# Sorted experts of a two-layer graph network: weights fetched in the routing stage, transposed hidden product, results scattered to node order, merge by plain loads

### What is the reference?

```python
def _L0_ffn_ref(x, router_w, router_b, W1, b1, W2, b2):      # E = 32, H = 64
    idx = jnp.argmax(xf @ router_w.T + router_b, axis=-1)
    h = jax.nn.relu(jnp.einsum('nd,ndh->nh', xf, W1[idx]) + b1[idx])
    return jax.nn.relu(jnp.einsum('nh,nhd->nd', h, W2[idx]) + b2[idx])

def _L1_ffn_ref(x, gate_w, gate_b, W1, b1, W2, b2):          # E = 8, H = 512
    probs = jax.nn.softmax(xf @ gate_w + gate_b, axis=-1)
    top2_vals, top2_idx = jax.lax.top_k(probs, 2)
    # sum over the two choices: weight * (gelu(x @ W1[e] + b1[e]) @ W2[e] + b2[e])

x = x + _L0_ffn_ref(_layernorm(x))      # end of layer 0
x = x + _L1_ffn_ref(_layernorm(x))      # end of layer 1
```

### What was edited?

The weights W1, b1 and W2 (and b2 in layer 0) get buffers of their own, and their loads and the clearing of the sorted buffer are issued at the start of `route_phase`. The scattered rows carry a 257th value, the number of the node's row in an output buffer in node order (offset by 256 spare rows for the padding). In `experts_phase` the first product has the weights of the step's expert as the stationary operand, copied by VectorE to a fixed place, and the tokens as the moving one: the middle units come out on the partitions, the bias enters with the activation, and the transpose back is gone. In layer 0 b2 is a 65th row of W2 against a row of ones; in layer 1 it is loaded into XN at the start of `experts_phase`. The results are scattered to node order by indirect DMA from GpSimd. `merge_phase` loads them five tiles at a time by plain DMA, and the output's stores go from SyncE's queue to ScalarE's, five tiles each.

```diff
+XE = D + 1
+TRASH = 2 * P
+def expert_weights(sp, g, w, layer, cfg, fw):
+    HR, HC = fw.HR, fw.HC
+    for c in (0, 1):
+        sp.dma_start(fw.W1[:, :, c, :], w1[:, c * P:(c + 1) * P, :].rearrange("e p h -> p e h")).then_inc(g.s_ffw, 16)
+    for c in range(HC):
+        sp.dma_start(fw.B1[:, :, c], b1[:, c * HR:(c + 1) * HR].rearrange("e p -> p e"),
+                     allow_slow_non_contiguous=True).then_inc(g.s_ffw, 16)
+        sp.dma_start(fw.W2[0:HR, c, :, :], w2[:, c * HR:(c + 1) * HR, :].rearrange("e p d -> p e d")).then_inc(g.s_ffw, 16)
+    if not layer:
+        sp.dma_start(fw.W2[HR:HR + 1, 0, :, :].rearrange("p e d -> p (e d)"),
+                     b2.rearrange("e d -> (e d)").partition_broadcast(1)).then_inc(g.s_ffw, 16)
...
 # route_phase
             def _(sp):
...
+                expert_weights(sp, g, w, layer, cfg, fw)
+                sp.wait_ge(s_z, 1)
+                for k in range(0, cfg.steps, 4):
+                    m = min(4, cfg.steps - k)
+                    sp.dma_start(flat(g.xe, k * P * XE, [m * XE, P], [1, m * XE]), g.zeros[:, 0:m * XE]).then_inc(g.s_zero, 16)
...
 # sort_phase
-            @block.sync
-            def _(sp):
-                sp.wait_ge(s_z, 1)
-                for k in range(0, STEPS_E, 4):
-                    m = min(4, STEPS_E - k)
-                    sp.dma_start(flat(g.xe, k * P * D, [m * D, P], [1, m * D]), g.zeros[:, 0:m * D]).then_inc(s_zero, 16)
...
+                    if j % T == 0:
+                        pool.wait_ge(s_id, j // T + 1)
                     pool.indirect_dma_start(
-                        out=flat(g.xe, 0, [D, STEPS_E * P], [1, D]),
+                        out=flat(g.xe, 0, [XE, STEPS_E * P], [1, XE]),
                         out_offset=bass.IndirectOffsetOnAxis(ap=g.rowi[:, j:j + 1], axis=0),
-                        in_=cut(XROWS, (j % T) * RW, [1, D]), in_offset=None).then_inc(s_sc, 16)
+                        in_=cut(XROWS, (j % T) * RW, [1, XE]), in_offset=None).then_inc(s_sc, 16)
...
+                dve.tensor_copy(cut(XROWS, D, [RW, T]), TOKEN[:, :]).then_inc(s_id, 1)
...
+                for k in range(1, TOP):
+                    dve.wait_ge(s_sc, 16 * k * T)
+                    number = cut(XROWS, D, [RW, T])
+                    dve.tensor_scalar(out=number, in0=number, scalar1=float(NP), scalar2=None, op0=ALU.add).then_inc(s_id, 1)
...
 # experts_phase: ScalarE
+                        act.wait_ge(s_h, done(k))
+                        act.wait_ge(s_wr, done(k))
+                        act.wait_ge(s_y, done(k - 2))
+                        for m in range(HC):
+                            last = act.activation(HT[0:HR, u, m * P:(m + 1) * P], ph[0:HR, u, m * P:(m + 1) * P],
+                                                  ACT.Gelu if layer else ACT.Relu, bias=BR[:, u, m:m + 1])
...
 # experts_phase: GpSimd
+                        pool.wait_ge(s_ix, done(k))
+                        pool.wait_ge(s_yo, done(k))
+                        pool.indirect_dma_start(
+                            out=flat(g.ye, 0, [D, ROWS], [1, D]),
+                            out_offset=bass.IndirectOffsetOnAxis(ap=IX[:, u:u + 1], axis=0),
+                            in_=YO[:, u, :], in_offset=None).then_inc(s_o[u], 16)
...
 # experts_phase: VectorE
+                dve.wait_ge(g.s_ffw, NWT)
+                def inputs(i, ex):
+                        dve.wait_ge(s_h, done(k - 2))
+                        dve.wait_ge(s_ht, done(k - 2))
+                        dve.tensor_copy(WR[:, u, :, :], cut(fw.W1, e * (2 * HID), [1, 2 * HID]).rearrange(
+                            "p (c h) -> p c h", c=2))
+                        dve.tensor_copy(BR[:, u, :], cut(fw.B1, e * HC, [1, HC])).then_inc(s_wr, 1)
+                        dve.wait_ge(s_xp, done(k))
+                        dve.tensor_copy(cut(NO, k, [1, 1]), XI[:, u, D:XE]).then_inc(s_no, 1)
+                        dve.tensor_copy(XT[:, u, :], px[:, u, 0:D]).then_inc(s_xt, 1)
+                def outputs(i, ex, again=True):
+                        if again:
+                            dve.wait_ge(s_o[u], 16 * i)
+                        dve.wait_ge(s_no, done(k))
+                        dve.tensor_tensor(out=IX[:, u:u + 1], in0=cut(NO, k, [1, 1]), in1=TR[:, u:u + 1],
+                                          op=ALU.max).then_inc(s_ix, 1)
                         dve.wait_ge(s_y, done(k))
...
+                with dve.Fori(2, TURNS - 1) as i:
+                    ex = of_steps(mybir.EngineType.DVE, i * 2 - 2, 6)
+                    inputs(i + 1, ex[4:6])
                     outputs(i - 1, ex[0:2])
-                    turned(i)
...
 # experts_phase: TensorE
-                        for c in (0, 1):
-                            last = pe.matmul(ph[:, u, 0:HID], XT[:, u, c * P:(c + 1) * P],
-                                             cut(g.XN, e * HID + W1 + c * NE * HID, [1, HID]), start=c == 0, stop=c == 1)
+                        pe.wait_ge(s_wr, done(k))
                         pe.wait_ge(s_xt, done(k))
+                        pe.wait_ge(s_ht, done(k - 2))
+                        for m in range(HC):
+                            for c in (0, 1):
+                                last = pe.matmul(ph[0:HR, u, m * P:(m + 1) * P], WR[:, u, c, m * HR:(m + 1) * HR],
+                                                 XT[:, u, c * P:(c + 1) * P], start=c == 0, stop=c == 1)
...
-                    hidden(i, ex[2:4])
                     inputs(i + 1)
-                    outputs(i - 1, ex[0:2])
-                    turned(i)
+                    hidden(i)
+                    outputs(i - 1, ex)
...
 # merge_phase
-                    pool.indirect_dma_start(
-                        out=Y[:, q % RING, :], out_offset=None, in_=flat(g.ye, 0, [D, cfg.steps * P], [1, D]),
-                        in_offset=bass.IndirectOffsetOnAxis(ap=g.rowi[:, j:j + 1], axis=0)).then_inc(s_g[q % RING], 16)
+                for m in range(GROUPS):            # 10 groups of 5 tiles, two buffers
+                    if m >= 2:
+                        sp.wait_ge(s_add, (m - 1) * G * TOP)
+                    for k in range(TOP):
+                        sp.dma_start(Y[:, m % 2, k, :, :], flat(g.ye, (TRASH + k * NP + m * G * P) * D, [D, P], [P * D, G], [1, D])
+                                     ).then_inc(s_l[m % 2], 16)
```

More of the change, by code:

```diff
@@ L1448, in _, with route_phase @@
                 dve.wait_ge(s_add, done(T // G - 1))
-def route_phase(nc, g, w, layer, cfg):
+XE = D + 1
+TRASH = 2 * P
+def expert_weights(sp, g, w, layer, cfg, fw):
+    w1, b1, w2, b2 = ((w.L0_ffn_W1, w.L0_ffn_b1, w.L0_ffn_W2, w.L0_ffn_b2) if layer == 0 else
+                      (w.L1_ffn_W1, w.L1_ffn_b1, w.L1_ffn_W2, w.L1_ffn_b2))
+    HR, HC = fw.HR, fw.HC
[8 more added lines that the diff above has]
+                     b2.rearrange("e d -> (e d)").partition_broadcast(1)).then_inc(g.s_ffw, 16)
+def route_phase(nc, g, w, layer, cfg, fw):
     names = ["s_go", "s_xs", "s_keep", "s_xtp", "s_xt", "s_lp", "s_lg", "s_mx", "s_ix", "s_ef", "s_oh", "s_e", "s_sub",
-             "s_ex", "s_sum", "s_ri"]
+             "s_ex", "s_sum", "s_ri", "s_z"]
     with phase(nc, names, ["s_w"]) as (held, sems):
-        (s_go, s_xs, s_keep, s_xtp, s_xt, s_lp, s_lg, s_mx, s_ix, s_ef, s_oh, s_e, s_sub, s_ex, s_sum, s_ri,
+        (s_go, s_xs, s_keep, s_xtp, s_xt, s_lp, s_lg, s_mx, s_ix, s_ef, s_oh, s_e, s_sub, s_ex, s_sum, s_ri, s_z,
          s_w) = sems
@@ L1605, in sort_phase @@
     names = ["s_up", "s_pw", "s_cn", "s_inc", "s_exc", "s_a", "s_b", "s_pos", "s_row", "s_cmp", "s_le", "s_s",
[L1606 to L1609, removed]
+             "s_tk", "s_ek", "s_er", "s_ei", "s_no", "s_id"]
+    with phase(nc, names) as (held, sems):
+        (s_up, s_pw, s_cn, s_inc, s_exc, s_a, s_b, s_pos, s_row, s_cmp, s_le, s_s, s_tk, s_ek, s_er, s_ei, s_no,
+         s_id) = sems
+        sems.append(g.s_zero)
         s_sc, = pool_sems(nc, ["s_sc"])
@@ L1724, in _, with experts_phase @@
                 pe.matmul(pc[0:1, 0:P], EK[:, :], g.ident[:, :], start=True, stop=True).then_inc(s_er, 1)
[L1727 to L1732, removed]
+def experts_phase(nc, g, w, layer, cfg, fw):
+    names = ["s_xp", "s_xt", "s_no", "s_wr", "s_h", "s_ht", "s_y", "s_ix", "s_yo", "s_one", "s_go", "s_tr"]
+    with phase(nc, names, ["s_l0", "s_l1"]) as (held, sems):
+        s_xp, s_xt, s_no, s_wr, s_h, s_ht, s_y, s_ix, s_yo, s_one, s_go, s_tr, s_l0, s_l1 = sems
+        sems.append(g.s_ffw)
+        s_l = (s_l0, s_l1)
+        s_o = pool_sems(nc, ["s_o0", "s_o1"])
         def sb(name, shape, dt=F32):
@@ L1737, in experts_phase, with of_steps @@
         NE, HID, TURNS = cfg.experts, cfg.hidden, cfg.steps // 2
[L1738 to L1746, removed]
+        HR, HC, HK = fw.HR, fw.HC, fw.HK
+        ROWS = TRASH + cfg.top * NP
+        W2 = fw.W2
+        XI = sb("xi", [P, 2, XE])
         XT = sb("xt", [P, 2, D])
-        HB = sb("hb", [P, 2, HID])
-        HA = sb("ha", [P, 2, HID])
```

(214 more changed lines are left out.)

64 lines of the change are left out of this document (15 added, 49 removed).

### What does the profiler show before the change?

One profiled execution on the slowest core, in us unless ns is written; L12 is line 12 of the kernel. 1 busy time (PEld: TensorE's weight loads), 2 busy tenths in 40 slices (PEclk: granted clock), 3 DMA queues, 4 the chain that ended last, 5 costly groups with the idle time before them and its releaser, 6 DMA issues. The chain is left out here.

```text
span 5431.1 us, 86827 instructions
## 1 busy us (share of the span) xinstructions
PE 3664.3 (67%) x14954; PEld 2292.5 (42%) x14955; DVE 3365.2 (62%) x8775; ACT 1713.2 (32%) x5347; POOL 2865.8 (53%) x2394
## 2 busy tenths in 40 slices
PE   0677667677899999550865995666766764049990
PEld 0333322222677777440643563333433434026660
DVE  4555567676999999651445556777777776024443
ACT  1233344343233223110002434555555551001110
POOL 1655488688788888113013326777777731510006
PEclk9888788788999999855558996777677775579995
DMA  8465577677677677705223104444444420431114
GB/s 281 90 109 103 103 120 118 97 117 99 107 107 104 102 102 99 212 30 173 89 86 129 41 18 111 118 120 117 115 115 116 116 61 2 178 134 63 62 57 143
DMA packets 425013, 578.86 MB, mean 107 GB/s; under 512 B 65828, under 2 KB 361083, under 8 KB 422260
## 3 DMA queue, kind: packets, MB, share of 16 engines
q0 software_dynamic: 184000, 280.60, 30.2%
q1 hardware_dynamic: 211176, 245.10, 14.9%
q10 hardware_dynamic: 29664, 51.54, 2.5%
HBM read 321.80 MB, written 256.05 MB: 106 GB/s over the span
## 5 line engine op out<-in xcount | busy, mean ns | idle before, releaser
L355 POOL DMA_INDIRECT agg<-rows,idx x880 | 1524.2, 1732 | 494.9 <-ACT rows L333 266.7
L2625 POOL DMA_INDIRECT ring<-projected,ix x880 | 866.0, 984 | 349.1 <-issue 235.6
L2910 PE MATMUL pa<-weighted,one_hot 128*128 128x264 f32 x1760 | 755.3, 556 | 337.7 <-DVE weighted L2751 326.4
L368 PE MATMUL pr<-XN,mt 128*128 x1760 | 670.1, 470 | 21.2 <-ACT rows L333 0.4
L2910 PEld LDWEIGHTS pa<-weighted,one_hot 128*128 128x128 f32 x1760 | 389.1, 256 | 603.6 <-issue 319.2
L1964 POOL DMA_INDIRECT y_in<-expert_out,expert_row x150 | 143.7, 958 | 857.6 <-PEq L1957 809.1
L339 ACT ACTIVATE mt<-pm 128x128 f32<-128x128 f32 x880 | 242.0, 275 | 754.6 <-PE pm L377 743.3
L2751 DVE TENSOR_TENSOR weighted<-ring,step_weight 128x264 f32<-128x264 f32 x880 | 365.5, 420 | 134.4 <-issue 126.2
L333 ACT ACTIVATE rows<-pr 128x260 f32<-128x260 f32 x880 | 341.0, 387 | 306.4 <-PE pr L368 280.2
L2840 ACT ACTIVATE one_hot<-distance,ones 128x128 f32<-128x128 f32 x880 | 353.4, 402 | 249.2 <-PE pa L2910 228.8
L2760 DVE TENSOR_TENSOR XN<-pa,XN 128x264 f32 x880 | 376.5, 428 | 83.1 <-PE pa L2910 58.0
(11 more groups left out here) (379 smaller groups left out, 6249.2 us busy)
## 6 DMA issues: line engine op xcount, KB each, us to landing
src_rows<-srows SPq DMA_DIRECT2D x110, 512.0 KB
agg<-WS ACTq DMA_DIRECT2D x16, 1625.0 KB, 27.3
agg_in<-agg SPq DMA_DIRECT2D x40, 650.0 KB, 7.1
xi<-expert_in SPq DMA_DIRECT2D x190, 128.0 KB, 2.1
expert_out<-yo ACTq DMA_DIRECT2D x190, 128.0 KB, 1.7
expert_in<-zeros SPq DMA_DIRECT2D x47, 512.0 KB, 5.2
agg<-rows,idx POOLq DMA_INDIRECT x880
ring<-projected,ix POOLq DMA_INDIRECT x880
```

Of the source, the lines that this page charges most:

```text
L355: pool.indirect_dma_start(out=self.g.agg[a][:, :], out_offset=bass.IndirectOffsetOnAxis(ap=self.IDX[:, h, j:j + 1], axis=0), in_=self.R[:, ...
L368: pe.matmul(self.pr[:, j % 2, 0:GW], self.MT[:, j % 4, :], cut(self.g.XN, at * GW, [1, GW]), start=True, stop=True).then_inc(self.s_r, 1)
L2625: pool.indirect_dma_start(out=RG[:, b, j, :], out_offset=None, in_=flat(g.xp, 0, [XW, NP], [1, XW]), in_offset=bass.IndirectOffsetOnAxis(a ...
L2910: pe.matmul(pa[:, j % 4, 0:AW], OH[:, j % 4, :], PR[:, j % 4, :], start=True, stop=True).then_inc(s_pa, 1)
```

### What were the times without the change?

| | before |
|---|---|
| time, median of 3 runs (lowest to highest) | 5439.04 us (5437.18 to 5441.92) |
| the profiled execution: its own time, its span | 5432.89 us, 5431.1 us |
| busy TensorE, its weight loads | 3664.3 us (67%), 2292.5 us |
| busy VectorE, ScalarE, GpSimd | 3365.2 us (62%), 1713.2 us, 2865.8 us |
| feed-forward, layer 0, sort to merge | about 2430 to 2890 us of the span |
| feed-forward, layer 1, sort to merge | about 4605 to 5431 us of the span |

### What happened to the run time?

Run time went up by 3.4%.

The change made the kernel slower: 5622.72 us median (5619.07 to 5628.25) against 5438.11 us, a ratio of 1.0344 with a 95% interval of 1.0329 to 1.0358. The profiled execution spans 5624.5 us against 5431.1.

The account below looks back on a forecast made before the run. Stages run one behind the other, each priced by its last-ending wait, with TensorE bounding layer 1's steps. Savings of 41+37+23+7+30+37+55+15-8 = 237 us led to 5202 us, range 5125 to 5270.

Parts of the forecast that it names:

- Weight loads and clearing moved into routing: Before the expert steps: loads hidden in routing save 41 and 37 us, clearing 7 and 23 (layers 0 and 1).
- Merges by plain loads: Merge of each layer: plain loads replace gathers, saving 15 us in layer 0 and 55 in layer 1.
- less 8 for the last scatters: End of each layer's expert phase: waiting for the last scatter's landing gives back 4 us per layer.
- the sum: Whole kernel: all forecast savings less the scatter landings, 237 us.
- Steps: Expert turns: without back transposes, layer 1 wins 30 us over 54 turns, layer 0 37 over 41.
- TensorE's price: Layer 1's first product: 32 instructions of 128 columns at 120 to 130 ns each take 3.8 to 4.2 us.
- The slower way: Expert turns: first product, activation, weight copy, next product not overlapping, some 4 us more per turn, 5582 us; slower 0.02.
- The clock in layer 0: Layer 0's expert turns: 75 us or more won if the denser stream lifts TensorE's clock to the upper level.

### Why was the prediction wrong?

The forecast was 5202 us (5125 to 5270) and 0.95 for faster; the kernel took 5622.72 us, 184.61 more than before. Its savings outside the expert steps came; the steps, which were to win 67 us, lost 357.5.

**The main cause.** The change put a copy of one column of row numbers, which frees the input buffer, behind VectorE's copy of the stationary weights, which waits for the activation, which waits for TensorE's second product of the turn before. So each turn (two steps of 128 rows) became one ring, in which every member waits for the one ahead: second product, activation, weight copy, row number, input load, transposes, first product. With the row numbers copied at the head of VectorE's turn and nothing else changed, the kernel took 5382.65 us (one run); with the copy of the transposed inputs moved up as well, 5298.44 us, which is 324 us less than the change as made and 0.9739 of the kernel before (0.9709 to 0.9770). So the order of VectorE's small copies decides the sign of the whole change.

- *Weight loads and clearing moved into routing, forecast 41 and 37 us for the loads, 7 and 23 for the clearing (layers 0 and 1).* Right in mechanism and about right in size: the gap between last scatter and first transpose shrank by 33.8 and 28.3 us, and the time before the scatters by 9.2 and 27.3. The loads were priced at nearly the whole gap of 44 us, but 12.0 and 18.2 us of it remain: the first input load is issued only 9.9 and 13.7 us after the last scatter began. The forecast gave routing over 100 us; its tiles take 63, and the loads and the clearing still end with them.
- *Merges by plain loads, forecast 15 and 55 us, less 8 for the last scatters.* Right: 13.2 and 56.2 us with those landings in them. The scatters to the sorted buffer grew by 6.1 us, which the sum did not hold. All outside the steps won 164 us in the profiled executions; the sum had 170.
- *Steps, forecast 30 and 37 us won; measured 274.4 and 83.1 us lost.* This is the step that failed. It priced a turn by TensorE's own instructions, as if VectorE, the loads and the activation went on beside it. TensorE's price was right: where it runs at its upper clock without waits, the 32 instructions of the first product take 3.83 us, inside the 3.8 to 4.2 forecast. But a turn of layer 1 takes 13.6 us (735.4 over 54), of which TensorE waits 4.1 for input loads, and the first product takes 5.14 us because the clock has fallen meanwhile. For layer 0 the term was too large even without the ring: TensorE's own work there fell only from 220.93 to 213.07 us, at granted clocks of 0.50 and 0.52, so at that clock the 209 us forecast for these steps (245.8 less 37) were less than TensorE needs.
- *The slower way.* The forecast named the chain of first product, activation, weight copy and next product, at some 4 us more per turn and 5582 us, with a chance of 0.02. Its size was near: against the forecast the steps lost 304 us in layer 1 (735.4 less 431) and 120 in layer 0 (328.9 less 209), or 5.6 and 2.9 us a turn. But that the time came out near 5582 us is in part luck, for this chain alone is not the cause: it stands unchanged in the kernel of 5298.44 us, whose layer 1 steps take 471.7 us instead of 735.4. What costs the time is what the change had put behind the weight copy: the row number with the input load that waits for it, and the copy of the transposed inputs. And the chance was far too small, since the order of waits in the new code was there to be read.
- *The clock in layer 0.* The forecast allowed it to rise. It stayed near its lower level (0.50 to 0.59 in windows of 20 us of layer 0's steps). The ring does not explain it: the kernel before had 0.50 there with TensorE busy for 220.93 of 248 us, and a kernel with VectorE's copies moved up, and two expert numbers read into registers in a turn instead of six, had 0.50 with 213 of 238 us busy. Why the clock stays low in layer 0 remains open.
- *What the ring is not.* With TensorE's second product ahead of its first, the activation is no longer held by it, and the kernel took 5673.54 us (one run): one wait taken out of a ring is worth nothing while the others still close it. Nor is it the form of the first product (32 instructions of 128 columns for 8 longer ones), which was the same in the kernel of 5298.44 us.
- *What was left of the gap.* VectorE's queue reads six expert numbers into registers in each turn, and with the loop's own work it stands still for about 3.1 us. With the moved copies ahead of these reads the kernel took 5256.32 us; with two reads for six and layer 1's second bias left out, 5257.61 us. Then layer 1's steps take 428.3 us, the forecast's 431, but layer 0's 237.3 where it had 209; TensorE's own 213 us at the lower clock are most of that. A weight copy that waits for the first product alone was not tried.

TensorE's clock shows this case's second-order cost. In the change's turn the granted clock is 1.00 when the second product ends, 0.56 when the last transposes come, 0.50 in the first 2.5 us of the first product and 1.00 by its end; with the row numbers moved up it stays at 1.00 in the turn shown and the first product falls from 5.14 to 3.83 us. Over layer 1's steps the first products' busy time falls from 279.0 to 213.3 us, so this is worth 66 us. The Trainium skill, page "TensorE: Matmul & The Clock Gate", Part 1, gives two levels, 1.2 GHz when idle and 2.4 GHz when busy. The trace agrees on the levels, with 0.50 and 1.00 within one turn, but not on the second condition in layer 0's steps, which ran at 0.50 while TensorE was busy for 220.93 of 248 us.

### What carries over to other kernels?

When a change adds an instruction that frees a buffer, write down what stands ahead of it on its engine, in program order, and follow the waits round until they close: a turn costs the longer of that ring and the busiest engine's own sum. Put cheap copies that release a load at the head of the engine's turn, ahead of anything that waits for a late stage, and ahead of register reads that they don't need. A forecast for a software pipeline needs this ring beside the sum of the bounding engine.

### What did the runs show of the hardware?

- Reading six values into registers on VectorE's queue took 1.12 us (median) for the load and 183 ns for each value's arithmetic; two values took 0.53 us and 190 ns each. The profile counts none of it as busy. In the change the gap was covered by the wait for the activation; with the row numbers and copies moved up it shows as "issue", 3.1 us in each turn of layer 1.
- The activation's table is loaded again in every turn (1283 ns, 48 loads in 48 turns of layer 1), where the kernel before loaded it once in layer 1's steps. In the kernel before the first activation stood ahead of the loop, in the change all stand inside; that this is the reason was not tried. The reload cost nothing in the change, as the activation waited 2.17 us longer for the second product. The Trainium skill, page "ScalarE: Activation LUTs", section "What ACT_TABLE_LOAD costs", gives about 1283 ns, and the trace agrees.
- Some 15 MB of weights, biases and clearing in layer 0 (232 GB/s) and 22 MB in layer 1 (356 GB/s), all beside routing, left the routing's own time as it was: 62.8 and 62.1 us of normalized tiles before, 62.8 and 62.0 after.
